# Gate rows fetched with two 128-partition DMAs for each expert instead of four 32-partition DMAs

## The chip, the cores and the metric

The kernel runs on one core of one Trainium2 chip. A core has a matrix engine (TensorE, "PE" in the profile), a vector engine (DVE), a scalar engine (ACT), GpSimd (POOL) and a sync engine (SP) which here only issues DMAs. Sixteen DMA engines move data between DRAM and the core's on-chip memory SBUF, which has 128 partitions. PSUM is the memory into which PE writes. The engines run their own instruction streams and wait for one another on semaphores. The metric is the device time of one execution in microseconds (us); lower is better.

## The reference, cut to what matters

The program is four transformer layers on `x` of shape 32 x 128 x 256: eight phases, one after the other, each an attention or a feed-forward block with a residual. The change is in the second phase, `L0f`, a feed-forward block with experts for each head. After a layer norm and a projection, each 256-wide row is cut into 8 heads of 32 values. A softmax over 16 experts is taken for each head, the two best are kept, and each head is sent through its experts:

```
h      = layernorm(x) @ Wm + bm            # 8 heads of 32
gates  = softmax(head @ expert_emb)        # 16 experts, the two largest kept, others 0
out    = sum_e gates[e] * (gelu(head @ W1[e] + b1[e]) @ W2[e] + b2[e])
x      = x + out @ Wo + bo
```

The kernel computes all 16 experts for all heads and multiplies by the gates, most of which are zero.

## The kernel before, in words

`head_experts_phase` (lines 2278 to 2732) handles the 32 batches in 8 turns of G = 4 batches, that is T = 512 columns. In a turn, E = 16 experts are walked in order, each with KT = 2 halves of the 256 features, so a turn has M = 32 steps `m` with `e = m // 2`.

For each step PE makes two hidden products into `L0f_Z` (line 2492), ACT applies gelu (line 2435, two instructions of 128 x 1024 for each step), PE multiplies by the second weights into `L0f_O` (line 2501), and DVE (`weigh`, line 2657) adds the bias and multiplies by the gates, read from the SBUF buffer `gb`. POOL adds the steps up (line 2411). `gb` lies in the scratch area, so its name in the profile is `params`.

The gates have to stand in `gb` in the layout of the output: partition 32q + c, half t, column n holds the gate of head 4t + q for column n, the same for all 32 c. So one row of gates is repeated over 32 partitions. DVE and PE make a compact table `gT` of 128 rows (row = head x 16 + expert) by 512 columns once a turn. SP stores it to DRAM (`store_gates`, line 2352, profile name `gates_dram`) and reads it back with a repeated source (`load_gates`, line 2361). `gb` has AHEAD = 4 slots, one for each expert in flight; one slot is 512 KB.

The order on SP sets when the slots fill. For each expert e of a turn SP waits until DVE has weighed expert e (`weighted`), and then issues the load of expert e + 4 into the slot that is now free. Between these, SP also issues for the next turn the 16 `stack_parts` (line 2346), copies inside SBUF that build the four-fold stack of activations which PE's first product of the next turn reads. At e = 12 it does `store_gates` for the next turn: it waits until DVE has emptied the new gate table out of PSUM (after step m = 28), stores it, waits for the store to land, and only then issues the first loads of the next turn. PE's `second_product` (line 2498) waits until DVE has weighed two steps back, since `L0f_O` has two slots.

The tables `wide[0..3]` are the semaphores on which DVE waits for a slot: each DMA adds 16.

Of the kernel before, what the change touches and what calls it, by code (L numbers as in the profile page):

```python
# [19 lines left out]
KT = D // P  # L20
# [12 lines left out]
def detach_wait(eng):  # L33

    eng.nop(nofuse=True)
# [2242 lines left out]
def head_experts_phase(nc, sh, phase, next_phase):  # L2278
# [6 lines left out]
    TURNS = BATCH // G  # L2285
    T = G * P
    E, NH = 16, 8
# [3 lines left out]
    AHEAD = 4  # L2291
# [8 lines left out]
    with ExitStack() as ctx:  # L2300
# [20 lines left out]
        gb = sh.scratch(phase, 8704, (AHEAD * KT, T)).rearrange("p (a t) n -> p a t n", a=AHEAD)  # L2321
# [10 lines left out]
        wide = [core.sem(f"gates_wide{n}") for n in range(AHEAD)]  # L2332
# [3 lines left out]
        @block.sync  # L2336
        def _(sp):
            def stack_parts(b, pieces):

                for piece in pieces:  # L2340
                    part, s = piece // 4, piece % 4
                    if piece == 0:
                        sp.wait_ge(high, (b.n + 1) * KT)
                    if piece == 8:
                        sp.wait_ge(low, (b.n + 1) * KT)
                    sp.dma_start(stack[32 * part:32 * part + 32, b.slot, :, s, :],
                                 (hi if part < 2 else lo)[32 * s:32 * s + 32, :, :]).then_inc(stacked, 16)

            def store_gates(b):
                sp.wait_ge(banks.emptied("gT"), banks.until_emptied("gT", b))  # L2350
                detach_wait(sp)
                sp.dma_start(sh.dram["gates"][b.n], gT[:, :]).then_inc(stored, 16)
                sp.wait_ge(stored, (b.n + 1) * 16)
                detach_wait(sp)

            def load_gates(b, e):

                for q in range(4):
                    row = q * E + e
                    pair = sh.dram["gates"][b.n, row:row + 4 * E + 1:4 * E, :]  # L2360
                    sp.dma_start(gb[32 * q:32 * q + 32, e % AHEAD, :, :],
                                 pair.unsqueeze(0).broadcast_to([32, KT, T])).then_inc(wide[e % AHEAD], 16)

            if next_phase:
                sh.load_params(sp, next_phase)
            start = Turn(0, 0)
            stack_parts(start, range(16))
            store_gates(start)
            for e in range(AHEAD):
                load_gates(start, e)  # L2370
            def turn(b, last=False):
                for e in range(E if not last else E - AHEAD):
                    if 6 <= e < 12 and not last:
                        stack_parts(b.plus(1), range(3 * e - 18, min(3 * e - 15, 16)))
                    if e == E - AHEAD:
                        store_gates(b.plus(1))
                    sp.wait_ge(weighted, b.n * M + (e + 1) * KT + CREDIT)
                    detach_wait(sp)
                    load_gates(b.plus((e + AHEAD) // E), (e + AHEAD) % E)

            turn(start)
            with sp.Fori(0, TURNS // 2 - 1) as i:
                for s in (1, 2):
                    turn(Turn(i, s))
            turn(Turn(0, TURNS - 1), last=True)
            for n in range(AHEAD):
                sp.wait_ge(wide[n], TURNS * (E // AHEAD) * 4 * 16)

        @block.gpsimd
        def _(pool):  # L2390
# [170 lines left out]
        def _(dve):  # L2561
# [88 lines left out]
            def weigh(b, m):  # L2650
                e = m // KT
                dve.wait_ge(summed, b.n * M + m + 1)
                dve.wait_ge(wide[e % AHEAD], b.n * (E // AHEAD * 4 * 16) + (e // AHEAD + 1) * 4 * 16)
                if m >= KT:
                    dve.wait_ge(mixed, b.n * ADDS + m - 3 + CREDIT)
                out = acc[:, b.slot, m, :] if m < KT else tmp[:, m % 2, :]
                dve.scalar_tensor_tensor(out=out, in0=O[:, m % 2, :], scalar=w["b2"][:, e:e + 1], in1=gb[:, e % AHEAD, m % KT, :],  # L2657
                                         op0=ALU.add, op1=ALU.mult).then_inc(weighted, 1)
# [21 lines left out]
            for s in (1, 3):  # L2680
                r = slice(32 * s, 32 * s + 32)
                last = dve.tensor_tensor(w1s[r, :, :], w["w1"][r, :, :], w1s[r, :, :], ALU.subtract)
# [16 lines left out]
            def turn(b, first=False, last=False):  # L2699
                nxt, before, far = b.plus(1), b.plus(-1), b.plus(2)  # L2700
                for m in range(M):
                    weigh(b, m)
                    if m in (17, 19) and not first:
                        add_out(before, (m - 17) // 2)
                    if last:
                        continue
                    if m in (1, 2):
                        empty_rows(nxt, m - 1)
                    if m in (6, 8):
                        empty_heads(nxt, (m - 6) // 2)  # L2710
                    if m in (10, 12):
                        low_part(nxt, (m - 10) // 2)
                    if 12 <= m < 27:
                        gate_part(nxt, m - 12)
                    if m == 28:
                        empty_gates(nxt)
                    if m in (0, 3, 4, 5, 29, 30):
                        norm_part(far, (0, 3, 4, 5, 29, 30).index(m))
                    if m == 31:
                        dve.wait_ge(norm_step, (far.n + 1) * Norm.STEPS)  # L2720
                        for pair in range(2):
                            norm_rows(far, pair)
# [442 lines left out]
```

## Time and profile before

| | us |
|---|---|
| three runs, median (lowest to highest) | 4108.41 (4108.35 to 4111.37) |
| the profiled execution, whole | 4108.35 |
| its span, first to last instruction | 4106.4 |
| phase `L0f`, from its first gelu (446.8) to its last weighing | 446.8 to 1096.6 |

Over the whole span PE is busy 76%, DVE 58%, ACT 40%, POOL 32%. The phase that changes takes some 650 of the 4106 us. Time outside the span is 2 us. Reading hint: "idle before" is time of the engine just before an instruction, with what released it; an arrow `<-` reads "waited for". In views of SP the column after the start is the length from the first of the merged issues to the end of the last, and SP's waits are shown apart.

### The profile page before, as it was taken

To read this page: it belongs to the slowest core of one execution; us is meant where nothing else is said; L and a number is where in the kernel's file an instruction comes from. 1 tells how busy PE (TensorE), PEld (TensorE's weight loads), DVE (VectorE), ACT (ScalarE), POOL (GpSimd) and SP (SyncE) were. 2 spreads that over 40 slices of the span, in tenths; PEclk is the share of its full clock that TensorE was granted. 3 is DMA by queue.
4 is the path that set the end of the run, shared out by engine and by line. 5 is a ranking of instruction groups with operands and counts; after the bars stand their busy time and mean duration, and the time that the engine had idled before them with its cause. 6 is when DMAs were issued, how large, how long until landed. Compare 5 with 4: busy or idle time off the path is not lost. (4 is left out here: it accounts for less than half of the span.)

```text
span 4106.4 us, 76637 instructions
## 1 busy us (share of the span) xinstructions
PE 3114.1 (76%) x24069; PEld 2184.5 (53%) x24078; DVE 2365.9 (58%) x5310; ACT 1662.6 (40%) x2763; POOL 1302.3 (32%) x1445
## 2 busy tenths in 40 slices
PE   4888699999889960996099999996664888841990
PEld 3666222222258850996077777774333566631980
DVE  4666666566345670444755555557997666660652
ACT  3665588888634410232033333332443455510110
POOL 1111354555324416202422322221000566615005
PEclk9999899999999975998599999998876999965995
DMA  2000344444330032222200000000002222232223
GB/s 89 12 13 8 110 116 121 121 121 119 97 123 15 15 139 86 67 70 77 96 6 6 5 5 5 6 5 15 0 0 86 88 93 96 73 104 89 91 90 119
DMA packets 179987, 266.54 MB, mean 65 GB/s; under 512 B 22544, under 2 KB 129424, under 8 KB 173712
## 3 DMA queue, kind: packets, MB, share of 16 engines
q1 hardware_dynamic: 167424, 230.87, 18.0%
q0 software_dynamic: 12432, 34.10, 2.6%
q8 instruction: 61, 1.00, 0.1%
q14 instruction: 70, 0.57, 0.0%
HBM read 194.62 MB, written 61.87 MB: 62 GB/s over the span
## 5 line engine op out<-in xcount | busy, mean ns | idle before, releaser
L2435 ACT ACTIVATE params<-L0f_Z,params 128x1024 f32<-128x1024 f32 x512 | 532.5, 1113 | 101.0 <-PE L0f_Z L2492 100.9
L2411 POOL TENSOR_TENSOR L0f_mixed<-L0f_mixed,L0f_gated 128x512 f32<-128x512 f32 x240 | 323.3, 1348 | 312.1 <-DVE L0f_gated L2657 311.5
L2492 PE MATMUL L0f_Z<-params,L0f_w_stacked 128*128 128x512 f16 x1024 | 298.6, 390 | 41.1 <-ACT params L2435 23.1
L2657 DVE SCALAR_TENSOR_TENSOR L0f_gated<-L0f_O,params 128x512 f32<-128x512 f32 x240 | 180.2, 751 | 243.7 <-PE L0f_O L2501 210.0
L2501 PE MATMUL L0f_O<-params 128*32 128x512 f32 x2048 | 276.1, 611 | 0.5 <-ACT params L2435 0.5
L937 POOL TENSOR_TENSOR L2x_probs<-L2x_probs,L2x_recip_den 128x512 f32<-128x512 f32 x129 | 134.0, 1039 | 417.7 <-DVE L2x_recip_den L1276 414.8
L2492 PEld LDWEIGHTS L0f_Z<-params,L0f_w_stacked 128*128 128x128 f16 x1024 | 71.1, 98 | 297.0 <-ACT params L2435 256.5
L994 ACT ACTIVATE L2x_kT<-L2x_gen 128x512 f32<-128x512 f32 x66 | 39.4, 597 | 416.2 <-PE L2x_gen L1089 416.2
L2121 ACT ACTIVATE L1ftiles_hidden<-L1ftiles_H,L1ftiles_b_tile 128x128 f32<-128x128 f32 x292 | 83.2, 368 | 302.8 <-PE L1ftiles_H L2144 302.8
L1256 DVE TENSOR_REDUCE L2x_row_max<-L2x_S 128x4 f32<-128x512 f32 x130 | 89.9, 692 | 131.6 <-PE L2x_S L1109 127.5
L2240 POOL DMA_INDIRECT L1fcombine_gathered<-rows_out_dram,L1f_slots x64 | 62.0, 968 | 286.7 <-PEq L2222 255.7
L2144 PEld LDWEIGHTS L3ftiles_H<-L3ftiles_rowsT,L3ftiles_w_tile 128*128 128x128 f32 x1168 | 144.7, 195 | 5.8 <-DVE L3ftiles_rowsT L2172 1.8
L2144 PE MATMUL L3ftiles_H<-L3ftiles_rowsT,L3ftiles_w_tile 128*128 128x128 f32 x1168 | 145.8, 279 | 1.0 <-DVE L3ftiles_rowsT L2172 1.0
L2144 PEld LDWEIGHTS L1ftiles_H<-L1ftiles_rowsT,L1ftiles_w_tile 128*128 128x128 f32 x1168 | 143.1, 193 | 5.3 <-DVE L1ftiles_rowsT L2172 1.7
L1736 DVE TENSOR_TENSOR L1x_products<-L1x_S,const_sb 128x512 f32<-128x512 f32 x128 | 82.5, 686 | 109.8 <-PE L1x_S L1646 109.8
L1084 PE MATMUL L2x_gen<-params,L2x_ctxT 128*128 128x512 f32 x264 | 130.9, 618 | 18.1 <-DVE L2x_xnT L1228 17.4
L2144 PE MATMUL L1ftiles_H<-L1ftiles_rowsT,L1ftiles_w_tile 128*128 128x128 f32 x1168 | 143.7, 277 | 1.0 <-DVE L1ftiles_rowsT L2172 1.0
L2240 POOL DMA_INDIRECT L3fcombine_gathered<-rows_out_dram,L3f_slots x64 | 60.9, 952 | 248.1 <-PEq L2222 228.9
L2154 PE MATMUL L1ftiles_Y<-params,L1ftiles_hidden 128*128 x576 | 136.2, 379 | 0.0
L1089 PE MATMUL L2x_gen<-L2x_xnT,params 128*128 128x128 f32 x1056 | 135.6, 282 | 0.0
L913 POOL TENSOR_SCALAR params<-L2x_kT,const_sb 128x512 f32<-128x512 f32 x132 | 90.4, 697 | 142.2 <-ACT L2x_kT L994 142.2
L1109 PE MATMUL L2x_S<-params,L2x_qT 128*128 128x256 f32 x520 | 134.5, 382 | 0.8 <-issue 0.8
(514 smaller groups left out, 7782.9 us busy)
## 6 DMA issues: line engine op xcount, KB each, us to landing
params<-gates_dram SPq DMA_DIRECT2D x512, 128.0 KB, 3.1
params<-side_dram SPq DMA_DIRECT2D x32, 1024.0 KB, 5.0
rows_in_dram<-L1froute_zero SPq DMA_DIRECT2D x2, 4864.0 KB, 23.3
L1ftiles_rows<-rows_in_dram SPq DMA_DIRECT2D x76, 128.0 KB, 2.0
rows_in_dram<-L3froute_zero SPq DMA_DIRECT2D x2, 4864.0 KB, 23.0
L3ftiles_rows<-rows_in_dram SPq DMA_DIRECT2D x76, 128.0 KB, 2.0
rows_out_dram<-L1ftiles_outputs SPq DMA_DIRECT2D x72, 128.0 KB, 1.7
rows_out_dram<-L3ftiles_outputs SPq DMA_DIRECT2D x72, 128.0 KB, 1.7
```

The lines of the kernel that those rows point to most:

```text
L937: pool.tensor_tensor(p[:, u % 2, :, :], p[:, u % 2, :, :], rc[:, u % 2, :].unsqueeze(2).broadcast_to([P, UH, P]), ALU.mult).then_inc(divid ...
L1084: mm = pe.matmul(banks.at(chunk)[:, 0:BT * P], cT[:, b.slot, k, :], w["wv"][:, k, n * BT * P:(n + 1) * BT * P], start=(k == 0), stop=(k == ...
L1089: mm = pe.matmul(banks.at(chunk)[:, t * P:(t + 1) * P], w["w" + name][:, k, (n * BT + t) * P:(n * BT + t + 1) * P], xnT[:, k, :] if name = ...
L1109: mm = pe.matmul(S[:, u % SR, t * n_side:(t + 1) * n_side, :], qT[:, b.slot, tile, :], kms[b.slot][:, m:m + n_side, tile, :], start=True, ...
L2144: mm = pe.matmul(H[:, b.slot, f, :], w1[:, b.slot, k, f * P:(f + 1) * P], rT[:, b.slot, k, :], start=(k == 0), stop=(k == KT - 1))
L2154: mm = pe.matmul(Y[:, b.slot, 0:D], hid[:, b.slot, f, :], w["w2"][:, bass.ds(e, 1), f, :].rearrange("p a d -> p (a d)"), start=(f == 0), s ...
L2240: pool.indirect_dma_start(out=both[:, t % 2, j, k, :], out_offset=None, in_=rows_out, in_offset=bass.IndirectOffsetOnAxis(ap=slot[:, k, t ...
L2411: pool.tensor_tensor(acc[:, b.slot, m % KT, :], acc[:, b.slot, m % KT, :], tmp[:, m % 2, :], ALU.add).then_inc(mixed, 1)
L2435: act.activation(hid[:, n % 4, :, :], Z[:, n % 2, :, :], ACT.Gelu, bias=w["b1"][:, n // 4:n // 4 + 1]).then_inc(hid_ready, 1)
L2492: mm = pe.matmul(Z[:, n % 2, s, :], w1s[:, e, :], stack[:, b.slot, t, 2 * half + s, :], start=True, stop=True)
L2501: mm = pe.matmul(O[at:at + 32, m % 2, :], w["w2"][:, e, :], hid[:, (2 * m + q // 2) % 4, q % 2, :], start=True, stop=True)
L2657: dve.scalar_tensor_tensor(out=out, in0=O[:, m % 2, :], scalar=w["b2"][:, e:e + 1], in1=gb[:, e % AHEAD, m % KT, :], op0=ALU.add, op1=ALU. ...
```

## The change

Three edits, all in `head_experts_phase`:

1. `load_gates` issues one DMA for each half t over all 128 partitions, two for each expert, instead of one for each quarter q over 32 partitions and both halves, four for each expert. The bytes are the same, 512 KB for each expert. The source pattern was 32 (step 0) x 2 x 512 and is now 4 (step 16 rows) x 32 (step 0) x 512; the destination was 32 partitions x 2 x 512 and is now 128 partitions x 512.
2. The 16 `stack_parts` of the next turn are issued four for each expert in e = 6 to 9, instead of three for each expert in e = 6 to 10 and one in e = 11.
3. The semaphore counts follow: 2 x 16 for each expert instead of 4 x 16.

```diff
             def load_gates(b, e):
 
-                for q in range(4):
-                    row = q * E + e
-                    pair = sh.dram["gates"][b.n, row:row + 4 * E + 1:4 * E, :]
-                    sp.dma_start(gb[32 * q:32 * q + 32, e % AHEAD, :, :],
-                                 pair.unsqueeze(0).broadcast_to([32, KT, T])).then_inc(wide[e % AHEAD], 16)
+                for t in range(KT):
+                    rows = sh.dram["gates"][b.n, t * 64 + e:t * 64 + e + 3 * E + 1:E, :]
+                    sp.dma_start(gb[:, e % AHEAD, t, :], rows.unsqueeze(1).broadcast_to([4, 32, T])).then_inc(wide[e % AHEAD], 16)
...
-                    if 6 <= e < 12 and not last:
-                        stack_parts(b.plus(1), range(3 * e - 18, min(3 * e - 15, 16)))
+                    if 6 <= e < 10 and not last:
+                        stack_parts(b.plus(1), range(4 * e - 24, 4 * e - 20))
...
-                sp.wait_ge(wide[n], TURNS * (E // AHEAD) * 4 * 16)
+                sp.wait_ge(wide[n], TURNS * (E // AHEAD) * KT * 16)
...
-                dve.wait_ge(wide[e % AHEAD], b.n * (E // AHEAD * 4 * 16) + (e // AHEAD + 1) * 4 * 16)
+                dve.wait_ge(wide[e % AHEAD], b.n * (E // AHEAD * KT * 16) + (e // AHEAD + 1) * KT * 16)
```

On SP, before, the first turn of `L0f` from its first store of gates on: L2352 is the store, L2361 the gate loads, L2346 the stack parts; the shape is that of the destination.

```order
L2352 DMA gates_dram<-L0f_gatesT 128x512
L2361 DMA params<-gates_dram 32x2x512 x40
L2346 DMA params<-L0f_h_high 32x2x512 x3
L2361 DMA params<-gates_dram 32x2x512 x4
L2346 DMA params<-L0f_h_high 32x2x512 x3
L2361 DMA params<-gates_dram 32x2x512 x4
L2346 DMA params<-L0f_h_high 32x2x512 x2
L2346 DMA params<-L0f_h_low 32x2x512
L2361 DMA params<-gates_dram 32x2x512 x4
```

On SP, now, the same place; the gate loads are L2360.

```order
L2352 DMA gates_dram<-L0f_gatesT 128x512
L2360 DMA params<-gates_dram 128x1x512 x20
L2346 DMA params<-L0f_h_high 32x2x512 x4
L2360 DMA params<-gates_dram 128x1x512 x2
L2346 DMA params<-L0f_h_high 32x2x512 x4
L2360 DMA params<-gates_dram 128x1x512 x2
L2346 DMA params<-L0f_h_low 32x2x512 x4
L2360 DMA params<-gates_dram 128x1x512 x2
```

There are half as many gate loads, each of twice the bytes, and the stack parts stand in fours. Where the turn ends, nothing changes places: before, SP has

```order
L2361 DMA params<-gates_dram 32x2x512 x4
L2352 DMA gates_dram<-L0f_gatesT 128x512
L2361 DMA params<-gates_dram 32x2x512 x16
```

and now

```order
L2360 DMA params<-gates_dram 128x1x512 x6
L2352 DMA gates_dram<-L0f_gatesT 128x512
L2360 DMA params<-gates_dram 128x1x512 x8
```

The store of the next turn's gates still stands between the last load of one turn and the first of the next.

## Rows read from the trace of the kernel before

**Rows 1.** Groups by line, phase L0f: busy us, mean ns | idle before <-releaser.

```profile
L2435 ACT ACTIVATE params<-L0f_Z,params 128x1024 f32<-128x1024 f32 x512 | 532.5, 1113 | 101.0 <-PE L0f_Z L2492 100.9
L2657 DVE SCALAR_TENSOR_TENSOR L0f_gated<-L0f_O,params 128x512 f32<-128x512 f32 x240 | 180.2, 751 | 243.7 <-PE L0f_O L2501 210.0 <-issue 9.9 <-POOL L0f_mixed L2411 5.9
L2657 DVE SCALAR_TENSOR_TENSOR L0f_mixed<-L0f_O,params 128x512 f32<-128x512 f32 x16 | 11.9, 748 | 18.8 <-PE L0f_O L2501 17.3 <-DMA params<-gates_dram 1.4
```

**Rows 2.** Timeline of DVE: start us, length us, instruction [idle before <-releaser].

```profile
453.38 1.38 DVE L122 TENSOR_SCALAR L0f_xn<-x_sb,L0f_ln_mean_var,L0f_ln_root 128x256 f32<-128x256 f32 x4
456.18 0.75 DVE L2657 SCALAR_TENSOR_TENSOR L0f_mixed<-L0f_O,params 128x512 f32<-128x512 f32 x1 [1.41 <-DMA params<-gates_dram]
...
537.70 0.74 DVE L2657 SCALAR_TENSOR_TENSOR L0f_mixed<-L0f_O,params 128x512 f32<-128x512 f32 x1
...
618.01 0.74 DVE L2657 SCALAR_TENSOR_TENSOR L0f_mixed<-L0f_O,params 128x512 f32<-128x512 f32 x1
...
1027.27 1.47 DVE L2657 SCALAR_TENSOR_TENSOR L0f_mixed<-L0f_O,params 128x512 f32<-128x512 f32 x2
...
1095.88 0.75 DVE L2657 SCALAR_TENSOR_TENSOR L0f_gated<-L0f_O,params 128x512 f32<-128x512 f32 x1 [0.75 <-PE L0f_O L2501]
```

**Rows 3.** Timeline of SP, first turn of L0f: start us, length us, issues.

```profile
449.25 0.35 SPq L2352 DMA_DIRECT2D gates_dram<-L0f_gatesT  x1
451.34 37.85 SPq L2361 DMA_DIRECT2D params<-gates_dram  x40
...
515.41 0.59 SPq L2346 DMA_DIRECT2D params<-L0f_h_low  x1
517.38 1.73 SPq L2361 DMA_DIRECT2D params<-gates_dram  x4
529.10 0.36 SPq L2352 DMA_DIRECT2D gates_dram<-L0f_gatesT  x1
```

**Rows 4.** Line 2361 (gate loads): SP's time for an issue, ns min/median/max; to landing.

```profile
L2361 SPq DMA_DIRECT2D params<-gates_dram x512: 311/317/1713, 451.3 to 1081.1; - x171
...
DMA to landing us min/median/max: 2.4/3.1/6.2
```

**Rows 5.** Line 2352 (gate store), and line 2346 (stack parts), likewise.

```profile
L2352 SPq DMA_DIRECT2D gates_dram<-L0f_gatesT x8: 354/382/389, 449.3 to 1018.5; - x8
...
DMA to landing us min/median/max: 2.0/2.1/2.1
...
L2346 SPq DMA_DIRECT2D params<-L0f_h_low x64: 591/596/622, 439.1 to 1005.2; - x64
```

**Rows 6.** Busy time by windows: ..., PEclk, share of 16 DMA engines, GB/s last.

```profile
2.00:14.00 12.00, 0.00 (x0) 0.00 (x0) 0.00 (x0) 0.00 (x0) 0.11 (x1) 1.00 1.03 358
434.00:445.00 11.00, 0.86 (x8) 0.67 (x6) 9.92 (x16) 1.91 (x2) 0.00 (x0) 0.68 0.37 93
454.00:462.00 8.00, 7.14 (x34) 2.31 (x34) 4.04 (x9) 4.10 (x4) 0.00 (x0) 0.79 0.97 232
465.00:468.00 3.00, 3.00 (x18) 1.24 (x17) 1.40 (x7) 2.20 (x3) 1.29 (x2) 1.00 0.31 116
620.00:690.00 70.00, 67.79 (x400) 20.63 (x392) 42.54 (x65) 62.28 (x61) 40.61 (x33) 1.00 0.44 115
446.80:1096.70 649.90, 608.23 (x3494) 174.59 (x3492) 382.69 (x624) 554.86 (x533) 350.88 (x281) 0.98 0.43 119
```

**Rows 7.** DMA view of the window 454 to 462 us: queue; issues, KB, us to landing.

```profile
q1 hardware_dynamic: 1129, 1.86, 97.2%
...
params<-gates_dram SPq DMA_DIRECT2D x15, 128.0 KB, 4.0
```

**Rows 8.** Timeline of PE, where the granted clock goes from half to full.

```profile
455.49 1.91 PE L2492 MATMUL L0f_Z<-params,L0f_w_stacked 128*128 128x512 f16 x4
457.33 1.63 PE L2501 MATMUL L0f_O<-params 128*32 128x512 f32 x8
458.89 0.66 PE L2455 MATMUL L0f_gen<-const_sb,L0f_xn 128*128 128x128 f32 x4
459.38 1.03 PE L2492 MATMUL L0f_Z<-params,L0f_w_stacked 128*128 128x512 f16 x4
460.35 1.07 PE L2501 MATMUL L0f_O<-params 128*32 128x512 f32 x8
```

## The prediction

> **What bounds the kernel now.** I read the groups of the phase first. ACT's 512 gelus are 532.5 us of the phase's 650, and every idle time of ACT ends with PE's hidden product [rows 1]; PE is busy 67.79 of 70 us in a quiet window [rows 6]. So ACT and PE share the bound. Next I asked whether the gate loads, the one thing that changes, are ever waited for. DVE's weighing waits 227.3 us in all for PE's product and 1.4 us for a gate load [rows 1]. That one wait is at the first step of the first turn [rows 2]; at later turns step 0 starts with no wait for a DMA. The first steps of the turns are at 456.18, 537.70, 618.01, ... 1027.27 [rows 2], so a turn takes (1027.27 - 456.18) / 7 = 81.6 us and an expert 81.6 / 16 = 5.1 us. Loads are four experts ahead, some 20 us, and land in a median of 3.1 us [rows 4]. They are hidden with room to spare, while they run on all the DMA engines: with nothing but gate loads under way (97.2% of the engines' time is queue q1, and its issues are line 2361 [rows 7]) the 16 engines are 0.97 busy [rows 6].
>
> **The change part by part.**
>
> *Fewer issues.* SP issues 256 gate loads instead of 512. At 317 ns [rows 4] the 256 that go are 81 us of SP's time, spread over 650. Nothing waits for SP's issuing: its loads are early. Worth 0. If an issue of the new shape costs 596 ns as the stack parts' do [rows 5], SP still spends less for an expert (1.2 against 1.3 us), so 0 again.
>
> *Stack parts in fours.* The last of the 16 is issued at 515.41 in the first turn [rows 3], and PE needs them at its next-to-last two gelus of the turn, near 535. Two experts earlier changes nothing; on SP they now stand ahead of the loads of e = 10 to 13, each with four experts in hand. 0.
>
> *The new shape.* This is the part that decides. The bytes are the same, but the source's outermost dimension was 32 copies and is now 4 rows, with the 32 copies inside. Every SP DMA of this phase before has an outermost dimension of 32 or 128 on both sides, and these filled 16 engines. If the DMA hardware deals out whole entries of the outermost dimension to its engines, then a source with 4 entries can occupy 4 engines, and the other 12 stand idle. No DMA of the trace has such a source, so no row decides it; I take it because a split is only simple along the dimension that both sides have outermost, and 4 and 128 have no common divisor above 4. The Trainium skill ("DMA: Bandwidth & Descriptors", section "Why a DMA increments its semaphore by 16 and not by 1") states this outright: the engine count is the largest number up to 16 that divides the slowest dimension of both patterns, and its rules for kernel authors warn of a small outermost dimension. By that rule this load runs on 4 engines. The trace agrees only in so far as the 32-deep loads use all 16.
>
> *The price of four engines.* An expert is 512 KB, 256 packets of 2048 bytes, now 64 on each of four engines. What a packet costs an engine comes from the windows, as share x 16 x 2048 B / rate:
> - Hardly any contention, 465 to 468 us: 0.31 x 16 x 2048 / 116 = 88 ns, so 5.6 us for an expert.
> - The whole phase: 0.43 x 16 x 2048 / 119 = 118 ns, so 7.6 us (the quiet window with 0.44 and 115 gives 125 ns, 8.0 us).
> - The burst of gate loads, 454 to 462: 0.97 x 16 x 2048 / 232 = 137 ns, so 8.8 us.
>
> All are above the 5.1 us in which an expert is now computed, so the loads become the bound in each case. Which one? The burst, at full share, moved 232 GB/s; the load of `x` into 128 partitions, at the same full share, moved 358 [rows 6]. The copies inside SBUF from 32 partitions to 32, at a share of 0.37, moved 93 GB/s, which is 0.37 x 16 x 1024 / 93 = 65 ns for 1 KB, against 1.03 x 16 x 1024 / 358 = 47 ns for the 1 KB pieces of `x`. So transfers where all engines work in one block of 32 partitions are slower for each packet when they are dense, by 38% (65 against 47) and 56% (137 against 88). In the new shape engine 0 would fill partitions 0 to 31 and engine 1 32 to 63 in step, and the queue never runs empty. The row nearest to that is the burst, whose queue never ran empty either: I take 8.8 us and keep 5.6 as the lower end. The Trainium skill ("SBUF — State Buffer", section "Door 1: The DMA port swizzle") puts partitions p and p + 32 on one port. By that, engines 0 and 1 would meet on a port all the time, and so would 2 and 3, which speaks for the dense row. The trace agrees that blocks of 32 partitions are slower, 232 against 358.
>
> *What comes on top in each turn.* The 64 KB stack parts still use all engines: 16 x 64 packets of 1 KB are 64 on each engine, at 65 ns 4.2 us, and they lie in the same rings as the loads. At the turn's end SP stores the gates and waits for the landing before it loads again. The four engines then run dry: the store takes 2.1 us from issue to landing [rows 5] and a load at least 2.4 [rows 4], of which about 1 us is hidden behind the load of e = 15 that is still in the rings. 3.5 us, with 0 and 4.5 as the ends.
>
> *The sum*, for 128 experts, 7 turns with stack parts and 7 boundaries, from the first load at 451.34 [rows 3]: 451.3 + 2.4 + 128 x 8.8 + 7 x (4.2 + 3.5) + 0.75 = 1634.8 for the end of the last weighing, which is now at 1095.88 + 0.75 = 1096.6 [rows 2]. Difference +538 us. On the profiled execution of 4108.35 (span 4106.4 and 2 outside, the median of the three runs being 4108.41) that is 4646; I say 4645. What goes in exchange, the single wait of 1.4 us, is inside this sum. The phases before and after do not change.
>
> **The rivals.**
>
> *A. Four engines, no slowing.* 88 ns for a packet: 451.3 + 2.4 + 128 x 5.6 + 7 x 7.7 + 0.75 = 1225, +129, 4237 us. For it: four engines ask for only a quarter of what sixteen ask, and most of the phase is not a burst. Against it: two engines may still be in each other's way wherever they are in step, and nothing pulls them out of step.
>
> *B. Four engines, the mean packet.* 118 ns, 7.6 us an expert: 451.3 + 2.4 + 972.8 + 53.9 + 0.75 = 1481, +385, 4493 us. The two engines of a pair drift apart part of the time.
>
> *C. All sixteen engines (the other side: not slower).* If the hardware flattens 4 x 32 to the 128 partitions of the destination before it divides, an expert's 512 KB goes out on 16 engines over all partitions, at the 358 GB/s of `x` rather than 232, in 1.5 us plus latency. The loads stay hidden, DVE's 1.4 us wait goes, and PE is not behind it: at that moment PE runs transposes released by DVE's line 122, which does not wait for gates. 4107 to 4109, no change. It decides by one number: from 5.1 us for an expert downwards nothing is paid, so already 10 engines would do.
>
> *D. TensorE's clock comes down.* With 8.8 us for an expert PE would be idle nearly half the time. Where PE came out of an idle stretch here, the granted clock was the lower of its two levels, 1.2 GHz: four hidden products took 1.91 us, against 1.03 at 2.4 GHz [rows 8]. PE needs 67.79 / 70 x 5.1 = 4.9 us for an expert at full clock, up to 9.8 at half. If the clock stays at half, PE and not the DMA is the bound: 128 x (9.8 - 8.8) = +128 more at most, up to 4773. Against it: PE would then be busy all the time, which is when it had the full clock.
>
> **How the numbers follow.** The forecast with four engines in pairs, 8.8 us an expert (8.2 to 9.5): 43%. B: 20%. A: 20%. D, or a packet slower still: 9%. C: 8%. The likeliest gives 4645. The range reaches from A with a little off (5.4 us an expert: 4211) to D: 4200 to 4775; left out are C and the worst of D, about 13%. The likeliest case's own range is 4560 to 4740. All cases but C are slower by over 0.2% (8 us, about what a measurement of this kernel can tell from no change): slower 0.92, same 0.07, faster 0.01.
>
> **What would show it.** Right: the landing time of line 2360 goes from about 3 to well over 10 us, since four experts queue up on few engines; DVE's weighing waits for `gates_dram` hundreds of us; the DMA share in the phase falls to about 0.25 (4 of 16 engines, all busy) plus a little for the stack parts, at 60 to 95 GB/s; the first steps of the turns are about 148 us apart; the granted clock of PE is below 1. For A the turns are about 95 us apart and the rate near 95 GB/s, for B about 128. The boundary shows as some 3.5 us in each turn in which the DMA share is near 0. Wrong: a landing of 2 to 4 us and a phase of 650 us would mean that the outermost dimension does not set the number of engines (C). A share near 1.0 with the low rate would mean that all engines run but a source row or a partition block holds them up, which none of my cases has.

## The result and the profile after

The changed kernel takes 4236.36 us (median of 4 runs, 4234.64 to 4239.06) against 4108.52 before (4108.35 to 4111.37). The ratio is 1.031, with a 95% interval of 1.0292 to 1.0328: slower by some 128 us. The profiled execution was a little quicker than the others, 4226.05 us with a span of 4224.1.

The prediction of 4645 missed. The time lies in its range of 4200 to 4775, and within 1 us of its rival A (4237), which had a chance of 20%. The likeliest case's own range, 4560 to 4740, missed by far.

The groups by line of the changed kernel, phase `L0f` (446.8 to 1226.1 us), answer to [rows 1]. Lines have moved up by two.

```profile
L2433 ACT ACTIVATE params<-L0f_Z,params 128x1024 f32<-128x1024 f32 x512 | 535.2, 1113 | 222.1 <-PE L0f_Z L2490 221.4
...
L2499 PE MATMUL L0f_O<-params 128*32 128x512 f32 x2048 | 289.2, 639 | 44.6 <-DVE L0f_gated L2655 37.5 <-DVE L0f_mixed L2655 7.0
L2655 DVE SCALAR_TENSOR_TENSOR L0f_gated<-L0f_O,params 128x512 f32<-128x512 f32 x240 | 178.8, 750 | 359.3 <-DMA params<-gates_dram 191.5 <-PE L0f_O L2499 139.3 <-issue 10.1
...
L2655 DVE SCALAR_TENSOR_TENSOR L0f_mixed<-L0f_O,params 128x512 f32<-128x512 f32 x16 | 11.8, 745 | 38.1 <-DMA params<-gates_dram 35.0 <-PE L0f_O L2499 3.2
```

The busy times of ACT and DVE are within 3 us of those of before. What is new is in the third column: DVE waits 191.5 + 35.0 = 226.5 us for gate loads, where it waited 1.4. ACT's idle time rises by 121 us, from 101.0 to 222.1, and the profile puts it on PE. PE passes on the wait: DVE has not weighed, so PE may not write `L0f_O` again, and PE does not get on to the next hidden product, for which ACT waits. Its second product waits 37.5 + 7.0 us for DVE, where the kernel before has

```profile
L2501 PE MATMUL L0f_O<-params 128*32 128x512 f32 x2048 | 276.1, 611 | 0.5 <-ACT params L2435 0.5
```

A reader who stopped at ACT's row would look at PE, whose own work is not the cause.

The windows of the changed kernel, columns as in [rows 6]:

```profile
454.00:462.00 8.00, 5.20 (x24) 2.28 (x24) 2.50 (x11) 2.22 (x3) 0.00 (x0) 0.79 0.23 71
564.00:599.00 35.00, 31.94 (x179) 11.40 (x180) 18.39 (x33) 25.32 (x24) 17.56 (x15) 0.95 0.26 97
620.00:690.00 70.00, 55.05 (x298) 16.31 (x296) 33.21 (x59) 44.64 (x43) 30.25 (x26) 0.93 0.27 96
446.80:1226.10 779.30, 642.28 (x3496) 184.96 (x3496) 376.68 (x627) 557.58 (x533) 347.91 (x281) 0.93 0.29 99
```

In the quiet window 620 to 690 the DMA share is 0.27, just over 4 of 16 engines, while the loads are what everybody waits for. Before, the same window had 0.44 and 115 GB/s [rows 6], and nobody waited. A low DMA share is here the sign of a DMA bound. The price of a packet, worked out as in the prediction, is 0.27 x 16 x 2048 / 96 = 92 ns. That window also holds stack parts and a turn's end. From 564 to 599 practically nothing but gate loads is under way, and there the price is 0.26 x 16 x 2048 / 97 = 88 ns, 5.6 us for an expert.

The first steps of turns and the last weighing, timeline of DVE, to be set beside [rows 2]:

```profile
462.19 0.75 DVE L2655 SCALAR_TENSOR_TENSOR L0f_mixed<-L0f_O,params 128x512 f32<-128x512 f32 x1 [5.45 <-DMA params<-gates_dram]
...
559.29 0.75 DVE L2655 SCALAR_TENSOR_TENSOR L0f_mixed<-L0f_O,params 128x512 f32<-128x512 f32 x1 [3.89 <-DMA params<-gates_dram]
...
655.96 0.75 DVE L2655 SCALAR_TENSOR_TENSOR L0f_mixed<-L0f_O,params 128x512 f32<-128x512 f32 x1 [4.03 <-DMA params<-gates_dram]
...
1142.60 1.41 DVE L2655 SCALAR_TENSOR_TENSOR L0f_mixed<-L0f_O,params 128x512 f32<-128x512 f32 x2 [4.06 <-DMA params<-gates_dram]
...
1224.65 1.41 DVE L2655 SCALAR_TENSOR_TENSOR L0f_gated<-L0f_O,params 128x512 f32<-128x512 f32 x2 [4.00 <-DMA params<-gates_dram]
```

A turn takes (1142.60 - 559.29) / 6 = 97.2 us, against 81.6. Of the turns shown, the first begins with a wait of 5.45 us for its first load and the others with one of about 4 us. The last weighing ends at 1226.1 instead of 1096.6, 129 us later. The timeline of SP, beside [rows 3]:

```profile
453.34 45.88 SPq L2360 DMA_DIRECT2D params<-gates_dram  x20
499.27 4.54 SPq L2346 DMA_DIRECT2D params<-L0f_h_high  x4
...
524.92 13.31 SPq L2360 DMA_DIRECT2D params<-gates_dram  x6
547.06 0.34 SPq L2352 DMA_DIRECT2D gates_dram<-L0f_gatesT  x1
550.51 13.51 SPq L2360 DMA_DIRECT2D params<-gates_dram  x8
```

and line 2360 by itself, to be set beside [rows 4]:

```profile
L2360 SPq DMA_DIRECT2D params<-gates_dram x256: 528/2304/5913, 453.3 to 1209.4; - x128
```

One issue now takes a median of 2304 ns, up to 5913, against 317 before. The eight issues at 550.51 take 13.51 us. Each of SP's waits for DVE between them takes less than 0.1 us; the last two issues alone take 5.91 and 2.67 us. So SP is held in the issue itself. The likely reason is that the queues of the few engines in use (the prediction calls them rings) are full, and an issue then lasts as long as these engines need to work off as many packets. The queues themselves are not in the trace, but the times fit. With loads on two engines (the run `rows2` below), where an issue puts 64 packets on each engine instead of 32, the median doubles; with loads on eight (`rows8`) it is near its shortest time:

```profile
L2360 SPq DMA_DIRECT2D params<-gates_dram x256: 516/5022/7502, 452.6 to 1875.2; - x128
```

```profile
L2360 SPq DMA_DIRECT2D params<-gates_dram x256: 596/616/1683, 453.2 to 1082.0; - x128
```

### The profile page after: what moved, and what is told of

It is laid out like the page before. It is cut to its first block and busy times, and to the rows that moved or that the text cites. A ratio compares the mean times of both kernels' runs of the same rounds, so it can differ in the third digit from the quotient of the medians.

```text
span 4224.1 us, 75997 instructions
## 1 busy us (share of the span) xinstructions
PE 3149.9 (75%) x24069; PEld 2196.5 (52%) x24078; DVE 2355.3 (56%) x5310; ACT 1665.2 (39%) x2763; POOL 1300.6 (31%) x1445
## 5 line engine op out<-in xcount | busy, mean ns | idle before, releaser
L2433 ACT ACTIVATE params<-L0f_Z,params 128x1024 f32<-128x1024 f32 x512 | 535.2, 1113 | 222.1 <-PE L0f_Z L2490 221.4
L2655 DVE SCALAR_TENSOR_TENSOR L0f_gated<-L0f_O,params 128x512 f32<-128x512 f32 x240 | 178.8, 750 | 359.3 <-DMA params<-gates_dram 191.5
L2490 PE MATMUL L0f_Z<-params,L0f_w_stacked 128*128 128x512 f16 x1024 | 310.4, 406 | 41.7 <-ACT params L2433 20.0
L2499 PE MATMUL L0f_O<-params 128*32 128x512 f32 x2048 | 289.2, 639 | 44.6 <-DVE L0f_gated L2655 37.5
```

The costliest lines, as they stand in the source:

```text
L2433: act.activation(hid[:, n % 4, :, :], Z[:, n % 2, :, :], ACT.Gelu, bias=w["b1"][:, n // 4:n // 4 + 1]).then_inc(hid_ready, 1)
L2490: mm = pe.matmul(Z[:, n % 2, s, :], w1s[:, e, :], stack[:, b.slot, t, 2 * half + s, :], start=True, stop=True)
L2499: mm = pe.matmul(O[at:at + 32, m % 2, :], w["w2"][:, e, :], hid[:, (2 * m + q // 2) % 4, q % 2, :], start=True, stop=True)
```

## The experiments

One theory and two rivals at the start. Theory 1: the source's outermost dimension of 4 puts each gate load on four DMA engines, and that alone costs. The rivals: 2, the regrouped stack parts; 3, the shape or the repeated source is slow whatever the engines. Afterwards: why did a packet cost 88 to 92 ns and not 137?

### Each edit alone

`stack_only` is the kernel before with this edit alone:

```diff
-                    if 6 <= e < 12 and not last:
-                        stack_parts(b.plus(1), range(3 * e - 18, min(3 * e - 15, 16)))
+                    if 6 <= e < 10 and not last:
+                        stack_parts(b.plus(1), range(4 * e - 24, 4 * e - 20))
```

> The kernel before with only the stack parts moved (fours in e = 6 to 9). Theory 1 (the gate loads run on four DMA engines, and that alone costs): no change, 4108 within 0.2%. Rival 2 (the regrouped stack parts delay the loads behind them on SP): part of the 128 us shows here, 4120 or more.

Measured: 4110.84 us, ratio 0.9996 (0.9986 to 1.0005). No change, as theory 1 had it.

`loads_only` is the kernel before with `load_gates` and its counts changed, the diff of the change without the two lines above.

> The kernel before with only the gate loads changed (two DMAs of 128 partitions, the source 4 rows by 32 copies); stack parts as before. Theory 1: the whole loss, 4236 within 10 us. Rival 2: clearly less than 4236, the rest being the stack parts' place.

Measured: 4245.7 us, ratio 1.032 (1.0295 to 1.0346); the whole change has 1.031 (1.0292 to 1.0328). The intervals overlap, and the loads carry the whole loss. Rival 2 is out.

### The outermost dimension, from 16 rows to 2

`rows16` changes only the source pattern of the changed kernel:

```diff
-                    rows = sh.dram["gates"][b.n, t * 64 + e:t * 64 + e + 3 * E + 1:E, :]
-                    sp.dma_start(gb[:, e % AHEAD, t, :], rows.unsqueeze(1).broadcast_to([4, 32, T]))...
+                    rows = sh.dram["gates"][b.n, t * 48 + e:t * 48 + e + 60 + 1:4, :]
+                    sp.dma_start(gb[:, e % AHEAD, t, :], rows.unsqueeze(1).broadcast_to([16, 8, T]))...
```

`rows8` has a step of 8 and `[8, 16, T]`, `rows2` a step of 16 and `[2, 64, T]`.

> The changed kernel, with the source pattern 16 rows by 8 copies instead of 4 rows by 32 copies; destination, bytes and number of DMAs are those of the changed kernel. The rows are not the ones that the layout asks for, so the gates are wrong and only the time counts. Theory 1 (the engine count is the outermost dimension): 16 engines, loads hidden, 4108 within 0.3%, DVE waits for gate loads under 5 us. Rival 3 (a repeated source in an inner dimension, or 128 partitions in one DMA, is slow in itself, whatever the engines): 4236 or near it.

> As the run with 16 rows, with 8 rows by 16 copies; again the gates are wrong and only the time counts. Theory 1: 8 engines, 32 packets of 88 ns for an expert are 2.8 us against 5.1 us of computing, so hidden: 4108 within 0.3%, DMA share in the phase no higher than 8/16. Rival 3: between 4108 and 4236, in proportion to the copies.

> The changed kernel with a source of 2 rows by 64 copies, destination as there; the gates are wrong and only the time counts. Theory 1: 2 engines, 128 packets each for an expert. At the changed kernel's 92 ns a packet 11.8 us an expert, so 451.3 + 2.4 + 128 x 11.8 + 54 + 1 = 2019 for the end of the weighing, +922, near 5030 us; DMA share 0.13 at about 45 GB/s. Each engine fills 64 partitions of its own (0 to 63, 64 to 127). Rival 3 (the copies themselves are slow): no clean doubling.

Measured: 16 rows 4115.36 us, ratio 1.0008 (0.9997 to 1.0019); 8 rows 4111.11, ratio 0.9996 (0.9987 to 1.0006); 2 rows 4916.11, ratio 1.1954 (1.1913 to 1.1996). Destination, bytes and number of DMAs are the same in all of them and in the changed kernel. The window 454 to 462, with 16 rows:

```profile
454.00:462.00 8.00, 6.00 (x22) 2.61 (x23) 4.49 (x12) 2.12 (x2) 0.00 (x0) 0.57 0.90 242
```

with 8 rows:

```profile
454.00:462.00 8.00, 5.35 (x24) 2.29 (x24) 4.94 (x15) 2.31 (x3) 0.00 (x0) 0.79 0.44 135
```

and the window 620 to 690 with 2 rows:

```profile
620.00:690.00 70.00, 36.30 (x172) 10.91 (x168) 21.11 (x41) 26.27 (x25) 12.77 (x10) 0.76 0.13 50
```

With loads queued the share is 0.90, 0.44, 0.26 and 0.13 for 16, 8, 4 and 2 outermost entries: near 16, 8, 4 and 2 engines of 16. DVE waits 2.0 us in all for gate loads with 16 rows, and 3.1 with 8. This shows theory 1. Rival 3 is out too: a source repeated in an inner dimension and 128 partitions in one DMA cost no time as long as 8 engines work. The knee lies between 4 and 8 engines. The prediction's threshold of 5.1 us for an expert puts it there: at its dearest price, 8.8 us on four engines, 4 x 8.8 / 5.1 = 7 engines would do, and not only the 10 that its rival C names.

With 2 rows I had expected 5030, from 92 ns a packet, and got 4916. The turns tell why. The first steps of turns 1 and 7:

```profile
646.21 0.75 DVE L2655 SCALAR_TENSOR_TENSOR L0f_mixed<-L0f_O,params 128x512 f32<-128x512 f32 x1 [7.90 <-DMA params<-gates_dram]
...
1732.72 1.41 DVE L2655 SCALAR_TENSOR_TENSOR L0f_mixed<-L0f_O,params 128x512 f32<-128x512 f32 x2 [8.02 <-DMA params<-gates_dram]
```

A turn takes (1732.72 - 646.21) / 6 = 181.1 us. Against the 97.2 of four engines that is 83.9 us for 16 x 64 more packets on an engine, 82 ns each. The 92 ns, a mean over a stretch with stack parts in it, were not the price of the next packet of a load. Two engines with nothing but loads on them have

```profile
660.00:690.00 30.00, 18.41 (x86) 5.93 (x84) 7.05 (x16) 12.83 (x12) 5.68 (x5) 0.78 0.13 48
```

which is 0.13 x 16 x 2048 / 48 = 89 ns, as with four (88).

### Do two engines slow each other in step?

This was the reason for the 137 ns in the forecast. `pair64` has two engines with 128 packets each for an expert, as `rows2`, but the two fill partitions p and p + 32 instead of halves of their own:

```diff
-                for t in range(KT):
-                    rows = ...
-                    sp.dma_start(gb[:, e % AHEAD, t, :], rows.unsqueeze(1).broadcast_to([4, 32, T]))...
+                for t in range(KT):
+                    for half in range(2):
+                        row = t * 64 + half * 2 * E + e
+                        rows = sh.dram["gates"][b.n, row:row + E + 1:E, :]
+                        sp.dma_start(gb[64 * half:64 * half + 64, e % AHEAD, t, :],
+                                     rows.unsqueeze(1).broadcast_to([2, 32, T]))...
```

> The gate loads as four DMAs of 64 partitions for each expert, source 2 rows by 32 copies; the gates are right. Again 2 engines with 128 packets each, but now the two engines fill partitions p and p + 32 in step, as the engine pairs of my forecast were to do. If such a pair slows each other (the reason for 137 ns in the forecast), a packet costs clearly more than in the run with 2 rows by 64 copies: up to twice, 17 to 23 us an expert, 5800 to 6600 us. If it does not: the same time as that run within 3%, near 5030.

Measured: 4994.78 us, ratio 1.2146 (1.211 to 1.2181), against 4916.11 of `rows2`. The first steps of turns 1 and 7:

```profile
657.42 0.75 DVE L2658 SCALAR_TENSOR_TENSOR L0f_mixed<-L0f_O,params 128x512 f32<-128x512 f32 x1 [8.34 <-DMA params<-gates_dram]
...
1798.30 1.41 DVE L2658 SCALAR_TENSOR_TENSOR L0f_mixed<-L0f_O,params 128x512 f32<-128x512 f32 x2 [10.00 <-DMA params<-gates_dram]
```

A turn takes 190.1 us, 5% more than 181.1. But the 5% is a mean of two kinds of turns. The turns that begin at 657.42 and 1615.35 take 183.5 and 183.0 us, hardly more than in `rows2`, and the four between them 192.3 to 194.9. A window in a quick turn, and one in the slow turn after it:

```profile
660.00:690.00 30.00, 16.23 (x78) 6.07 (x76) 7.42 (x18) 12.70 (x12) 5.07 (x4) 0.80 0.13 48
870.00:900.00 30.00, 15.11 (x71) 5.44 (x68) 4.59 (x7) 9.03 (x9) 6.03 (x6) 0.72 0.13 44
```

That is 89 ns a packet, the price of `rows2`, and 0.13 x 16 x 2048 / 44 = 97 ns. The DMAs are the same in both kinds, so neither the shared partitions alone nor the double number of DMAs decides; what does was not traced. A steady slowing by half, 137 ns against 88, is ruled out. The changed kernel says so too: its four engines fill partitions p and p + 32 in step and pay 88 ns. My forecast's reason falls.

### What made a packet dear in the burst before

The 137 ns came from the burst of the kernel before: 16 engines, blocks of 32 partitions, all engines reading the same two rows. Three kernels take two of these conditions apart, the block and the repeated rows; in all of them 16 engines run and the loads stay hidden. `distinct32` (kernel before):

```diff
-                    pair = sh.dram["gates"][b.n, row:row + 4 * E + 1:4 * E, :]
-                    sp.dma_start(gb[32 * q:32 * q + 32, e % AHEAD, :, :],
-                                 pair.unsqueeze(0).broadcast_to([32, KT, T]))...
+                    table = sh.dram["gates"][b.n].rearrange("(t r) n -> r t n", t=KT)
+                    sp.dma_start(gb[32 * q:32 * q + 32, e % AHEAD, :, :], table[e + 4 * q:e + 4 * q + 32])...
```

> The kernel before, with the same four DMAs of 32 partitions for each expert, but each partition reads a row of its own instead of all 32 the same two rows; the gates are wrong and only the time and the packets count. The time stays near 4110. In the burst of the first loads (454 to 462 us) a packet costs 137 ns before. If that is due to all engines writing into one block of 32 partitions, it stays 130 to 140 ns; if it is due to all engines reading the same rows, it falls to 85 to 100 ns, about 330 GB/s at full share.

`distinct128` (changed kernel) loads the whole table of 128 rows, `sh.dram["gates"][b.n, :, :]`, into `gb[:, e % AHEAD, t, :]`:

> The changed kernel, with each of its two DMAs reading 128 different rows into 128 partitions, no copies; the gates are wrong and only the time and the packets count. 16 engines by theory 1: near 4110 us. With 16 rows by 8 copies a packet cost 0.90 x 16 x 2048 / 242 = 122 ns in the burst. If repeated rows are what costs, here 85 to 95 ns; if it is the number of engines at work at the same time, 120 ns stays.

`distinct64` is `pair64` with `sh.dram["gates"][b.n, row:row + 64, :]` as the source and `row = t * 32 + half * E + e`:

> The changed kernel with four DMAs of 64 partitions for each expert, 64 different rows each, no copies, so all 16 engines run with 4 partitions each; the gates are wrong and only the time and the packets count. The time stays near 4110. In the burst of first loads a packet cost 140 ns with blocks of 32 partitions and 94 ns with 128. If two engines slow each other because partitions p and p + 32 share one way in, it stays near 140 here; if only neighbours within 4 partitions do, or the size of the block matters, it is clearly below, 95 to 115 ns.

One execution each: `distinct32` 4106.63, `distinct128` 4114.68 and `distinct64` 4105.82 us, with the kernel before between 4106.8 and 4124.2 beside them. The window 454 to 462 with 32, 128 and 64 partitions, in this order:

```profile
454.00:462.00 8.00, 4.90 (x27) 1.81 (x20) 4.80 (x20) 2.45 (x3) 0.00 (x0) 0.78 0.86 202
```

```profile
454.00:462.00 8.00, 5.91 (x22) 2.59 (x23) 4.46 (x13) 2.12 (x2) 0.00 (x0) 0.57 0.74 259
```

```profile
454.00:462.00 8.00, 6.51 (x32) 2.23 (x32) 4.16 (x10) 3.42 (x4) 0.00 (x0) 0.79 0.71 201
```

A single burst is a weak witness. `stack_only` has the very loads of the kernel before, and its burst reads

```profile
454.00:462.00 8.00, 4.89 (x26) 2.10 (x23) 4.88 (x18) 2.12 (x2) 0.00 (x0) 0.79 0.74 199
```

which is 122 ns where the kernel before has 137. So the table has two columns: the first burst (share x 16 x 2048 / rate), and the mean length of the trace's records of 2 KB packets in the 8 us that begin 3 us after the issue of a gate store, over all eight stores, with the lowest and the highest of the eight.

| engines | partitions in a DMA | source rows | first burst, ns | all eight turns, ns |
|---|---|---|---|---|
| 16 | 32 | 2, repeated (before) | 137 | 121 (102 to 138) |
| 16 | 32 | 2, repeated (`stack_only`) | 122 | 120 (104 to 134) |
| 16 | 32 | different | 139 | 131 (115 to 144) |
| 16 | 64 | different | 116 | 111 (107 to 113) |
| 16 | 128 | different | 94 | 98 (94 to 102) |
| 16 | 128 | 16, repeated 8 times | 122 | 124 (114 to 136) |
| 8 | 128 | 8, repeated 16 times | 107 | 105 (96 to 115) |
| 4 | 128 | 4, repeated 32 times (changed) | 106 | 103 (91 to 117) |

Three things hold in both columns. With 16 engines and different rows, the price falls from blocks of 32 to 64 to 128 partitions (116 and 111 stand about where the expectation for 64 had them, 95 to 115; from 64 to 128 the number of DMAs is halved too). In a block of 32, different rows are not cheaper than repeated ones. Over 128 partitions with 16 engines, repeated rows are dearer than different ones, 124 against 98. The 137 of the forecast was the dear end of a price that changes from turn to turn, with a mean of 121, and also within a burst: the first one enters the right column with 122, because its 8 us begin some 2 us earlier.

What the number of engines does is less plain. With repeated rows over 128 partitions, 16 engines pay more than 8 in both columns. Between 8 and 4 there is no difference here (107 and 106, 105 and 103); only away from the start of a turn are four engines down at 88. And 16 engines with different rows pay 98, so the number alone does not make a packet dear. No run had four engines in a block of 32: how much of the step from 137 to 88 is due to fewer engines, and how much to the wider block, is not shown. Neither makes a packet dear when little is under way: in the sparse window of the kernel before, 465 to 468 [rows 6], 16 engines in blocks of 32 had 88 ns too.

By the Trainium skill ("SBUF — State Buffer", section "Door 1: The DMA port swizzle") a block of 64 reaches the same ports as one of 32; if the ports alone decided, 111 should be near 131. The measurement decides: they are not the whole of it. What else grades the price was not settled, and no run took it further.

### The stack parts as a term of the sum

`no_stack` is the changed kernel with short copies in the loop's stack parts:

```diff
+                    n = T if isinstance(b.n, int) else 16
-                    sp.dma_start(stack[32 * part:32 * part + 32, b.slot, :, s, :],
-                                 (hi if part < 2 else lo)[32 * s:32 * s + 32, :, :]).then_inc(stacked, 16)
+                    sp.dma_start(stack[32 * part:32 * part + 32, b.slot, :, s, 0:n],
+                                 (hi if part < 2 else lo)[32 * s:32 * s + 32, :, 0:n]).then_inc(stacked, 16)
```

> The changed kernel, in which the stack parts copied in the loop (for turns 2 to 7) move 32 bytes a row instead of 1 KB; the hidden products of those turns read old data, so only the time counts. If the stack parts cost engine time on the four engines that carry the loads, as a term of my sum has it (64 packets of 1 KB at 65 ns, 4.2 us a turn), the six turns give back 6 x 4 = 25 us less what the small packets still cost, 4212 or so. If they ran beside the loads for nothing, 4236 stays within 4 us.

Measured: 4217.48 us, ratio 1.0255 (1.0231 to 1.028), against 1.031 of the changed kernel: 0.55%, 23 us less. The first steps of turns 2 and 7:

```profile
651.44 0.75 DVE L2656 SCALAR_TENSOR_TENSOR L0f_mixed<-L0f_O,params 128x512 f32<-128x512 f32 x1 [4.38 <-DMA params<-gates_dram]
...
1120.08 1.41 DVE L2656 SCALAR_TENSOR_TENSOR L0f_mixed<-L0f_O,params 128x512 f32<-128x512 f32 x2 [4.61 <-DMA params<-gates_dram]
```

(1120.08 - 651.44) / 5 = 93.7 us a turn against 97.3 of the changed kernel over the same turns: 3.6 us, where the sum had 4.2. A copy that was free before has a price once it stands in the queues of the engines that bound the phase.

## Why the prediction was wrong, point by point

*What bounds the kernel now; loads hidden with room to spare.* Right for 16 engines, and for 8 (`rows8`).

*Fewer issues, 0; stack parts in fours, 0.* Right: `rows16` and `rows8` issue as few loads as the changed kernel and take the time of before, and `stack_only` has the regrouped parts alone. An issue of the new shape takes a median of 616 ns in `rows8`, near the 596 that the prediction feared, and costs nothing. In the changed kernel an issue takes a median of 2304 ns and not 317 to 596, but that follows from the four engines' backlog.

*The new shape puts a load on four engines.* Right. No row of the trace before showed it; the ladder of 16, 8, 4 and 2 rows does. Of the rule in the Trainium skill ("DMA: Bandwidth & Descriptors", section "Why a DMA increments its semaphore by 16 and not by 1") all four runs are what it says: the slowest dimension of the source sets the number of engines.

*The price of a packet on four engines.* This step failed. The sum had 137 ns and 8.8 us for an expert; the run has 88 ns and 5.6 us where loads alone are under way, the low end that the prediction kept, and 92 ns over the quiet window. Three errors stand in it. I carried a price measured with 16 engines in a block of 32 partitions over to 4 engines over 128 partitions, because its queue never ran empty; but the change had altered both conditions. I took the price from one burst, and the eight bursts of that same trace have a mean of 121. And I supported it with pairs of engines in step, which `pair64` measures at 5% over its turns, and at 97 ns against 89 in its slow ones. The excess, 128 x (8.8 - 5.6) = 410 us, is all of the distance between 4645 and 4236.

*What comes on top in each turn, 4.2 + 3.5 us.* The stack parts measured 3.6. The boundary is seen in the changed kernel's windows around the store at 642.96:

```profile
642.00:646.00 4.00, 3.76 (x24) 0.69 (x24) 2.86 (x6) 3.92 (x4) 2.55 (x2) 1.00 0.35 133
646.00:648.50 2.50, 2.30 (x14) 0.47 (x14) 1.98 (x4) 2.36 (x3) 1.14 (x1) 1.00 0.01 4
648.50:652.00 3.50, 1.42 (x10) 0.16 (x8) 3.14 (x6) 1.77 (x2) 1.41 (x2) 1.00 0.26 92
652.00:655.00 3.00, 2.94 (x21) 1.42 (x21) 0.00 (x0) 1.82 (x2) 0.00 (x0) 1.00 0.20 59
655.00:660.00 5.00, 4.07 (x26) 0.91 (x23) 2.66 (x5) 4.02 (x5) 0.00 (x0) 1.00 0.27 102
```

The engines are dry for 2.5 us, not 3.5. But the sum had taken the store to land in 2.1 us, and with the loads queued it takes longer. Line 2352 in the changed kernel has

```profile
DMA to landing us min/median/max: 2.0/3.4/4.1
```

And there is a stretch of 3 us at 59 GB/s that I had not foreseen, in which a packet costs 0.20 x 16 x 2048 / 59 = 111 ns. Why was not tried.

Rival A's sum for a turn, 16 x 5.6 + 4.2 + 3.5 = 97.3 us, meets the measured 97.2, and that is in part luck. Four engines that move 97 GB/s need 4 x 2048 / 97 = 84 ns for a packet, if none of them pauses; the records overlap a little, and so show 88. By this estimate the loads of a turn take 86 us and not 90, the stack parts 3.6, and some 7 us are left for the boundary and the slow stretch behind it, where A had 3.5. The packets were put too dear and the boundary too cheap by about the same.

*D, the clock.* The granted clock fell from 0.98 to 0.93 in the phase, as part of PE's work came after waits. At 0.93 PE's 4.9 us for an expert would be about 5.3 (an estimate), still less than the loads' 5.6, and PE is busy 55.05 of 70 us in the quiet window. Nothing shows that the clock bounded, and no run tried it apart.

*What would show it.* DVE's wait for hundreds of microseconds, the share of about 0.25 plus a little (0.29) and the turns near 95 us came as said for A. The profile has no landing time for these loads; DVE's waits and SP's issue times stand in for it.

By the traces the phase loses 129 us, and the whole span 118 in the profiled execution; the medians differ by 128. The missing 11 us lie behind the phase: from its last weighing to the end, the profiled execution takes 3009.8 us before and 2998.1 in the changed kernel, but 3022.2 in `loads_only` and 3009.4 in `no_stack`, whose code there is the same. Single executions vary by about that much: 25 runs of the kernel before, beside the first experiments, lay between 4105.4 and 4120.7.

## What to carry to other kernels

Halving the number of DMAs is no gain if it changes what stands outermost: before merging loads, look at the slowest dimension of both patterns, and keep it a multiple of 16, or as many as the bandwidth needs. A broadcast keeps all engines busy with the copies outermost when there are many of them; put inside, the few distinct rows decide. When carrying a price from one window to another, first ask which of its conditions the change alters, above all how many engines share the path and which partitions they fill, and take it from more than one burst. Read a DMA share of a fourth beside a long wait for a DMA as four engines of sixteen at their limit.

## What the runs showed of the hardware that I had not expected

- On 4 engines that read repeated rows into 128 partitions, with nothing else under way, a 2 KB packet takes 88 ns, and on 2 engines 89. At the starts of turns it is 103 with 4 engines, 105 with 8 and 124 with 16; with 16 and different rows 98.
- Two engines that fill partitions p and p + 32 in step take 5% longer for a turn than two in separate halves (190.1 against 181.1 us), but unevenly: some turns run at 89 ns a packet, others at 97.
- With 16 engines, blocks of 32, 64 and 128 partitions cost 131, 111 and 98 ns a packet at the starts of turns when all rows are different.
- The same loads cost between 102 and 138 ns a packet from one turn's start to another in one execution.
- When the few engines in use are behind, SP's wait moves from the semaphore into the DMA issue: 317 ns became a median of 2304 with four engines and 5022 with two.
- A store of 256 KB on all 16 engines lands in 2.1 us when the loads before it are done, and in a median of 3.4 us (up to 4.1) behind loads that queue on four of them.
